# Deformable sampling: where TensorE makes a tap's products

### What is the reference?

```python
def deform_conv(x, off_w, off_b, mod_w, mod_b, reg_w, k, pad):
    ...
    offset = conv2d(x, off_w, off_b, pad)
    mask = 2.0 * jax.nn.sigmoid(conv2d(x, mod_w, mod_b, pad))
    ...
    py = base_y + off[:, :, 0]
    px = base_x + off[:, :, 1]
    sampled = bilinear_sample(x, py, px) * mask[:, None]
    O = reg_w.shape[0]
    return jnp.einsum('bckhw,ock->bohw', sampled, reg_w.reshape(O, C, k * k))
```

### Which lines change?

TensorE's products follow one tap behind (`BEHIND`) and no longer two (`LAG`), and stand in front of the next tap's transposes. ScalarE's part follows: the sums are copied out one tap earlier, the special cases of a group's first two taps go, and its loops start where those of the other engines do.

```diff
--- before.py
+++ after.py
@@ -405,7 +405,6 @@
     assert TAPS % SLOTS == 0
     UPS = TAPS // SLOTS
     LOOPS = {2: 6, 2 + 6 * SLOTS: 5}
-    ACT_LOOPS = {2 + SLOTS: 5, 2 + 6 * SLOTS: 5}
 
     SORT_AT = (53, 6 * SLOTS + 1)
     STAGE_AT = (6 * SLOTS + 1, 54)
@@ -510,14 +509,14 @@
         fused_counted = sem("fused_counted")
         aside_ps = conv_ps[:].rearrange("p a b -> p (a b)")
         block = ctx.enter_context(nc.Block())
-        def group_loop(eng, unit, after=lambda g, ring, tap: None, loops=LOOPS):
+        def group_loop(eng, unit, after=lambda g, ring, tap: None):
 
 
             for g in range(GROUPS):
                 ring = g % 2
                 tap = 0
                 while tap < TAPS:
-                    rounds = loops.get(tap, 0) if g < LOOPED else 0
+                    rounds = LOOPS.get(tap, 0) if g < LOOPED else 0
                     if rounds:
                         with eng.Fori(0, rounds) as i:
                             for j in range(SLOTS):
@@ -954,6 +953,10 @@
             convolve(nc, pe, t, 1, 0, 0, 1)
             for g in range(GROUPS):
                 for tap in range(TAPS):
+                    if tap >= BEHIND:
+                        known(g, tap - BEHIND)
+                    elif g > 0:
+                        known(g - 1, TAPS + tap - BEHIND)
                     turn(g, tap, tap % 2)
                     for half, c in ((0, g + 2), (1, g + 1), (1, g + 2)):
                         begin, end = CONV_AT[half]
@@ -962,13 +965,9 @@
                         at = tap - TAPS if half == 1 and c == g + 2 else tap
                         if c < GROUPS and begin <= at < end:
                             convolve(nc, pe, t, c, half, at - begin, end - begin)
-                    if tap >= LAG:
-                        known(g, tap - LAG)
-                    elif g > 0:
-                        known(g - 1, TAPS + tap - LAG)
                     if g >= LOOPED:
                         hidden(since(g, tap))
-            for tap in range(TAPS - LAG, TAPS):
+            for tap in range(TAPS - BEHIND, TAPS):
                 known(GROUPS - 1, tap)
 
         @block.scalar
@@ -1026,24 +1025,16 @@
                 return HALVES * ((g + 1) * len(BRANCHES) + br - 1) + 1
 
 
-            def finish(g, step):
-
-                if step < BEHIND:
-                    operands(g, TAPS - BEHIND + step, (TAPS - BEHIND + step) % 2)
-                elif g + 1 < GROUPS:
-                    operands(g + 1, step - BEHIND, (step - BEHIND) % 2)
-                copy_out(g, len(BRANCHES) - 3 + step)
-
             def unit(g, ring, use, tap, slot, pair):
                 weigh(g, use, tap, slot)
-                if isinstance(tap, int) and tap < LAG:
-                    finish(g - 1, tap)
-                    return
-                operands(g, tap - BEHIND, 1 - pair)
-                if isinstance(tap, int) and tap == LAG:
-                    copy_out(g - 1, len(BRANCHES) - 1)
-                if isinstance(tap, int) and tap - LAG - 1 in LAST_TAP:
-                    copy_out(g, LAST_TAP.index(tap - LAG - 1))
+                if isinstance(tap, int) and tap < BEHIND:
+                    operands(g - 1, TAPS - BEHIND + tap, 1 - pair)
+                else:
+                    operands(g, tap - BEHIND, 1 - pair)
+                if isinstance(tap, int) and tap <= BEHIND:
+                    copy_out(g - 1, len(BRANCHES) - 1 - BEHIND + tap)
+                if isinstance(tap, int) and tap - BEHIND - 1 in LAST_TAP:
+                    copy_out(g, LAST_TAP.index(tap - BEHIND - 1))
 
             def hidden(at):
 
@@ -1093,10 +1084,11 @@
                     stage(g + 2, 1, range(shift, min(shift + 2, KMAX)))
 
             stage(1, 0)
-            group_loop(act, unit, after, ACT_LOOPS)
-            for step in range(LAG):
-                finish(GROUPS - 1, step)
-            copy_out(GROUPS - 1, len(BRANCHES) - 1)
+            act.sem_inc(acc_free, BEHIND)
+            group_loop(act, unit, after)
+            operands(GROUPS - 1, TAPS - BEHIND, (TAPS - BEHIND) % 2)
+            for br in range(len(BRANCHES) - 1 - BEHIND, len(BRANCHES)):
+                copy_out(GROUPS - 1, br)
```

### Where does the old version spend its time?

One profiled execution on the slowest core, in us unless ns is written; L12 is line 12 of the kernel. 1 busy time (PEld: TensorE's weight loads), 2 busy tenths in 40 slices (PEclk: granted clock), 3 DMA queues, 4 the chain that ended last, 5 costly groups with the idle time before them and its releaser, 6 DMA issues. The chain is left out here.

```text
span 8920.1 us, 96432 instructions
## 1 busy us (share of the span) xinstructions
PE 5647.7 (63%) x22687; PEld 3437.6 (39%) x22687; DVE 5302.7 (59%) x10560; ACT 4466.7 (50%) x11844; POOL 4837.7 (54%) x4571
## 2 busy tenths in 40 slices
PE   6555555556565655555565655565658899576768
PEld 5333333333333333333333333332224444263654
DVE  4454555555555555555455545555545799898983
ACT  3444444444444444444444444444544377696961
POOL 2555555555555555555555555555540299393850
PEclk8787888788888878788787888787779999697998
DMA  5665656556565655565565656566752000122243
GB/s 180 200 183 168 190 177 187 173 182 190 178 184 178 193 174 183 176 186 177 177 185 174 185 175 187 173 186 197 230 177 90 25 31 34 45 102 89 90 139 133
DMA packets 584389, 1400.50 MB, mean 157 GB/s; under 512 B 94035, under 2 KB 258144, under 8 KB 579424
## 3 DMA queue, kind: packets, MB, share of 16 engines
q0 software_dynamic: 308224, 1006.95, 37.8%
q1 hardware_dynamic: 273506, 385.08, 12.9%
q10 hardware_dynamic: 2304, 4.20, 0.1%
HBM read 1314.13 MB, written 81.67 MB: 156 GB/s over the span
## 5 line engine op out<-in xcount | busy, mean ns | idle before, releaser
L629 POOL DMA_INDIRECT st_corners<-corner_table,df_rows x3840 | 3650.6, 951 | 2982.1 <-DVE df_rows L683 1211.2
L890 PE MATMUL df_turn_ps<-main_ident,df_sampled 128*128 128x128 f32 x3840 | 753.1, 329 | 2700.2 <-issue 1551.5
L670 DVE TENSOR_TENSOR st_corners<-st_corners,df_part_ps 128x512 f32<-128x512 f32 x960 | 660.2, 688 | 2952.1 <-ACT df_part_ps L1001 2416.5
L1009 ACT ACTIVATE df_turned<-df_turn_ps 128x512 f32<-128x512 f32 x961 | 573.3, 597 | 3469.6 <-remote 1979.6
L901 PE MATMUL df_acc_ps<-df_turned,df_tapw 128*128 128x512 f32 x3840 | 2179.0, 697 | 16.4 <-DMA df_tapw<-in_tap_w_dram 12.8
L890 PEld LDWEIGHTS df_turn_ps<-main_ident,df_sampled 128*128 128x128 f32 x3840 | 489.2, 163 | 3574.4 <-issue 2311.4
L1001 ACT ACTIVATE st_corners<-st_corners,df_share 128x128 f32<-128x128 f32 x3840 | 1216.7, 391 | 15.0 <-DMA st_corners<-corner_table,df_rows 12.5
L1001 ACT ACTIVATE df_part_ps<-st_corners,df_share 128x128 f32<-128x128 f32 x3840 | 1182.3, 355 | 29.8 <-DVE df_sampled L675 17.8
L173 PE MATMUL st_conv_ps<-st_ow,st_patch 128*128 128x147 f32 (+1 forms) x6272 | 1162.4, 340 | 20.0 <-issue 20.0
L173 PEld LDWEIGHTS st_conv_ps<-st_ow,st_patch 128*128 128x128 f32 x6272 | 1055.9, 230 | 31.2 <-issue 30.6
L901 PEld LDWEIGHTS df_acc_ps<-df_turned,df_tapw 128*128 128x128 f32 x3840 | 821.2, 232 | 626.8 <-issue 613.2
(11 more groups left out here) (373 smaller groups left out, 5565.2 us busy)
## 6 DMA issues: line engine op xcount, KB each, us to landing
df_tapw<-in_tap_w_dram SPq DMA_DIRECT2D x962, 128.0 KB
sc_c_row<-c SPq DMA_DIRECT2D x128, 512.0 KB, 3.6
st_corners<-corner_table,df_rows POOLq DMA_INDIRECT x3840
y_b<-st_outs SPq DMA_DIRECT2D x128, 256.0 KB
l1f_w<-in_w_dram SPq DMA_DIRECT2D x32, 1024.0 KB, 6.7
fu_spare<-y_b SPq DMA_DIRECT2D x64, 256.0 KB
f_y_in<-y_b SPq DMA_DIRECT2D x64, 256.0 KB, 5.7
u<-dw_u SPq DMA_DIRECT2D x64, 256.0 KB, 2.1
```

What stands on the lines that cost most here:

```text
L629: nc.gpsimd.indirect_dma_start(corners[slot][:, j].rearrange("p v c -> p (v c)"), None, tables[g // GPB], bass.IndirectOffsetOnAxis(ap=row ...
L670: nc.vector.tensor_tensor(left, left, part_ps[:, :, 0, :], ALU.add).then_inc(paired, 1)
L890: t = nc.tensor.transpose(turn_ps[:, j * TILE:(j + 1) * TILE], sampled[pair][:, j, :], ident[:])
```

### What were the times without the change?

| what | value |
|---|---|
| time, median of 3 | 8909.2 us |
| profiled execution, its time; its span | 8921.87 us; 8920.1 us |
| TensorE, VectorE, ScalarE, GpSimd busy | 63%, 59%, 50%, 54% |
| products (L901) x3840: busy, mean of one | 2179.0 us, 697 ns |
| transposes (L890) x3840: busy | 753.1 us |
| convolution for the offsets (L173) x6272: busy | 1162.4 us |
| ScalarE's copy of a turned tap (L1009) x961: busy, idle before | 573.3 us, 3469.6 us |
| taps' weights loaded between 3000 and 3400 us | 59 |
| granted clock of TensorE, 3000 to 3400 us | 0.79 |

### What was expected?

The prediction took a ring of TensorE, ScalarE and VectorE in the deformable stage to bound the kernel. From 8909 us it took 497 (three quarters of 662) and added 65: 8477 us, predicted as 8480, range 8240 to 8800.

### What happened to the run time?

The edit cost 0.87% of the run time.

The kernel became slightly slower: 8993.8 us against 8909.2 us (medians of 11 runs each), a ratio of 1.0087 with a 95% interval of 1.006 to 1.0113. I had forecast 8480 us. The profiled execution took 9011.2 us, its span is 9009.4 us; before it was 8920.1 us. All of it lies in the deformable stage: from ScalarE's first copy of a turned tap to its last it is 6511 us before and 6604 us after.

A forecast was written before the change was run, and what follows sets the result against it.

The forecast's parts named there:

- a ring: Deformable stage: TensorE, ScalarE and VectorE hand each tap on in turn; an undisturbed tap falls from 4.2 to 3.5 us.
- 662 us: Deformable stage: 0.69 us of TensorE waiting for ScalarE's copy, saved on each of 960 taps, before deductions.
- the one on the stops: ScalarE's 8.7 us remote waits, every fourth tap or so, stay and swallow their own tap's saving, leaving 497 us.
- The copy of a branch's sums: ScalarE's 1.02 us copy, hidden before, now precedes each branch's first product: 64 x 1.02 = 65 us back.
- GpSimd's issuing as a floor: Deformable stage: issuing gathers takes 5.0 us a tap, a floor of 4800 us under some 6500, so it limits little.
- The way to the other side: Deformable stage: faster taps only lengthen the stops, sums' copies are paid on top; near 8975 us; slower given 0.07.
- a fetch begun a fixed time before: First possible reason for a slower kernel: ScalarE's 8.7 us wait is the end of such a fetch; slower given 0.07.
- late tap weights: Second possible reason: weights come late beside the gathers, their load having 5.1 us in place of 6.5; slower given 0.07.

### Why was the prediction wrong?

The forecast took an undisturbed tap to be bounded by a ring: ScalarE's copy of the turned tap waited for products two taps old, and TensorE's next transposes waited for the copy. That was read rightly. With the products in front a tap takes 3.3 us (3.5 forecast) where it took 4.2, and ScalarE's waits for the products went from 1109 to 54 us, though 648 us came back as waits for the transposes that now stand behind them. With half of the gathers left out in both versions, the change is worth 600 us (6245 against 6845 us, one time each); the forecast had 662 us less 65 for the copies of the sums where nothing else takes of it.

The step that failed is the one on the stops. In the kernel before ScalarE stands about every fourth tap for 8 us or so on something the trace calls remote (a stop). I took that for a fixed toll that stays as it is and swallows one saving in four. It is neither fixed in number nor in length. The intervals of 8 us and over between two of ScalarE's copies of a turned tap went from 244 with a mean of 11.7 us to 282 with a mean of 12.7 us, which costs 729 us; the rest went from 715 at 5.11 us to 677 at 4.46 us, which brings 636 us (38 intervals passed from the short side to the long one). The difference, 93 us, is by how much the stage is longer.

The main cause is this: TensorE's signals that a tap is turned or multiplied reach ScalarE over 3 us and up to 17 us late while GpSimd issues gathers without a pause, and the time saved between the stops is spent in them. ScalarE's waits for such late signals grew from 1980 to 2603 us. That the gathers bring the stops was shown by taking half of them away: no signal came over 3 us late with either order, and the 600 us appeared that are missing with whole gathers. With the products moved in front of the transposes but still two taps behind, the taps between the stops were faster still (mean 3.87 us), the stops longer (15.8 us) and the kernel 2.4% slower.

The copy of a branch's sums was charged 64 x 1.02 = 65 us, and its mechanism was right: it now stands in front of a branch's first product, in 63 of 64 cases, for some 51 us in all. How the 85 us of loss divide between these copies and the longer stops is not shown: if the copies cost their full 51 us, the stops took back the whole saving and 34 us more. The version with the products in front and two taps behind has the same copies in the ring, some 50 us, and lost 208 us; there the stops did take back more than was saved.

GpSimd's issuing as a floor far below (4800 us of some 6500) was right as a sum and misleading as a reading. Its 1.25 us a gather does not fill the stage, but its pauses are part of the ring: with GpSimd held to two taps ahead of the summed tap in place of four the stops went, the waits for the gathers' landing took their place, and the new order took 1.004 of the kernel before on the same chip, where with four taps ahead it took 1.009.

The way to the other side was named, that faster taps only lengthen the stops, and its time, 8975 us, is near the measured one. That nearness is luck, as the two reasons given for it, a fetch begun a fixed time before and late tap weights, are not what was found. TensorE's waits for the weights went from 13 to 23 us only, and in a stop ScalarE's copy waits for the transposes' signal, which needs no weights. I gave that side 0.07 although I had no reason for the wait of 8.7 us, which took 1980 us of the stage, three times the 662 us that the change was to save before deductions. What held it could have been asked of the trace: the engines recorded as done and the signal that came later.

What stays open is why the signals come late. With half the bytes and as many gathers the stops stayed, and they stayed with a quarter of TensorE's matmuls left out. With half the gathers they went, and with at most 8 gathers in a run they went in the new order, while in the old order 69 of 326 such runs still had a signal over 3 us late. Whether it is GpSimd's issuing or the gathers' completions, 16 to each, was not tried apart. One more candidate is the recording itself. Of a gather's 16 completions the trace holds 3 to 4 in the kernel after, some 7 with two taps ahead and about 12 with half the gathers, all with the new order, so it is thinnest where the signals are late. TensorE's own updates are not: of the transposes' 960 the trace holds 782 in the kernel after and 678 with two taps ahead. The Trainium skill, "NOTIFIC — the notification-queue block" (7.1 Overflow: three behaviours, one of which stalls the engine), says that the block which writes such records can stall the producer of them when its ring is full; no run here shows whether it does.

### What carries over to other kernels?

A wait that recurs and that the trace can't name need not be a constant: before a change that speeds the work around it is priced, find what starts it and what ends it, because it may grow by just what is saved. To see whether a shortened ring is worth anything, take the suspected other limit away in both versions (here half the gathers): 600 us apart there, and 85 us the other way as they are, says at once that the change does what it is for and that something else takes its gain. When a run is meant to leave a cost out, look in its trace whether the cost has gone: here the version meant to keep the sums' copies out of the ring still had them there, and only the wait list (169 us, 35 times) told. Compare an engine's recorded end with the time of its semaphore update; where the two part, look for what holds the signal before calling the engine slow.

### What did the runs show of the hardware?

- TensorE's semaphore updates came 0.01 us after the recorded end in undisturbed taps and over 3 us after it in 118 of 125 of GpSimd's runs of 12 gathers in the kernel after, while VectorE's came on time: all 460 recorded updates of its sums in that stage came 0.01 us after the recorded end, one of them at 3112.39, in the middle of a stop.
- In 384 runs of 8 gathers, two taps ahead with the new order, one update was over 3 us late; of 326 such runs with the old order 69 had one, 4.2 us late at most.
- A gather of 128 rows takes GpSimd 1.25 us to issue whether a row is 2 KB or 1 KB; the last of a tap's four landed 2.5 us (2 KB) and 1.5 us (1 KB) after its issuing had ended (medians, in the kernel after and with half the bytes).
